# Graph attention with a layer norm: the scores' and V's matmuls of one graph interleaved chunk by chunk

### Which function is being tuned?

```python
output = jnp.einsum('bni,io->bno', feature, weight)          # V
q = jnp.einsum('bni,io->bno', feature, wq)
k = jnp.einsum('bni,io->bno', feature, wk)
alpha = jnp.einsum('bno,bmo->bnm', q, k)
alpha = jnp.maximum(alpha, 0.0) * (graph != 0).astype(alpha.dtype)
alpha = jax.nn.softmax(alpha, axis=1)
gnn = jnp.einsum('bnm,bmo->bno', alpha, output)
x = _layernorm(x + gnn, axis=-1)                              # eps 1e-5, no scale or bias
```

### What was edited?

A new function `both(E)` takes the place of `right(E)` followed by `left(E)` for each graph of a unit but its first, and but the very last graph of all. Chunk by chunk, it issues a 256-column matmul of `right` and then the 384-column matmul of `left` with the same stationary operand. The matmuls, their operands and their number are the same; `right_summed` now rises one matmul before `left_summed`, and `attend(E - 1)` follows both as before. No other engine's program is changed.

```diff
+            def both(E):
+
+                slot, n, q = E // PACK % 3, 0, q_block(E)
+                for i in range(CH):
+                    for data, mov in ((x_hi, moving_hi), (x_hi, moving_lo), (x_lo, moving_hi)):
+                        nodes = data[:, slot, i, E % PACK, :]
+                        narrow = nc.tensor.matmul(vs_psum[:, E % 2, V0 + LEFT:S0 + P], nodes, mov[:, i, 3:q + 1:q - 3, :],
+                                                  start=(n == 0), stop=(n == 3 * CH - 1))
+                        wide = nc.tensor.matmul(vs_psum[:, E % 2, V0:V0 + LEFT], nodes, mov[:, i, 0:3, :],
+                                                start=(n == 0), stop=(n == 3 * CH - 1))
+                        n += 1
+                narrow.then_inc(right_summed, 1)
+                wide.then_inc(left_summed, 1)
+
             def attend(E):
...
                 for e, E in enumerate(here[1:], 1):
                     if e >= 2:
                         pe.wait_ge(v_lo_done, E - 1)
-                    right(E)
                     if E == ELEMENTS - 1:
 
+                        right(E)
                         attend(E - 1)
                         left(E)
                     else:
-                        left(E)
+                        both(E)
                         attend(E - 1)
```

### What does the profiler show before the change?

One profiled execution on the slowest core, in us unless ns is written; L12 is line 12 of the kernel. 1 busy time (PEld: TensorE's weight loads), 2 busy tenths in 40 slices (PEclk: granted clock), 3 DMA queues, 4 the chain that ended last, 5 costly groups with the idle time before them and its releaser, 6 DMA issues.

```text
span 876.6 us, 13883 instructions
## 1 busy us (share of the span) xinstructions
PE 864.2 (99%) x4898; PEld 786.9 (90%) x4898; DVE 706.1 (81%) x1590; ACT 497.2 (57%) x947; POOL 656.1 (75%) x481
## 2 busy tenths in 40 slices
PE   9999999999999999999999999999999999999996
PEld 5879989898998989989899998989989899998996
DVE  3897878888787887878888787887878878788776
ACT  5654655646565474655646565474655646566453
POOL 3998687877878788687887868878787886867531
PEclk9999999999999999999999999999999999999999
DMA  8151533526244261523516244262533616344141
GB/s 311 37 189 53 182 89 122 185 68 197 97 136 129 85 218 59 173 92 120 192 63 199 100 124 142 84 208 69 168 97 108 204 53 202 106 112 154 40 141 49
DMA packets 46869, 113.10 MB, mean 129 GB/s; under 512 B 5200, under 2 KB 5200, under 8 KB 42576
## 3 DMA queue, kind: packets, MB, share of 16 engines
q1 hardware_dynamic: 46800, 112.22, 39.7%
HBM read 78.64 MB, written 33.55 MB: 128 GB/s over the span
## 4 chain that ended last, share of the span: by engine, by line
PE 95%; POOL 4%; DVE 0%; DMA 0%; issue 0%; ACT 0%; POOLq 0%
PE vs_psum L443 29%; PE vs_psum L459 20%; PE vs_psum L434 19%; PE q_psum L434 14%; PE out_psum L476 3%; PE out_psum L471 3%; PE out_psum L479 3%; POOL t_sum L683 1%; POOL t_lo L688 1%; POOL s_lo L699 1%; POOL x_lo L659 1%; PE out_psum L356 0%; PE q_psum L356 0%; DMA wqk_raw<-wqkT 0%; PE q_psum L350 0%; PE out_psum L474 0%
## 5 line engine op out<-in xcount | busy, mean ns | idle before, releaser
L659 POOL TENSOR_TENSOR x_lo<-xT_raw,x_hi 128x1024 fp32r<-128x1024 f32 x62 | 149.3, 2419 | 101.0 <-ACT x_hi L520 79.3
L564 ACT ACTIVATE x_rows<-x_rows,shift,rstd 128x512 f32<-128x512 f32 x127 | 102.0, 815 | 147.3 <-DVE shift L876 144.9
L443 PE MATMUL vs_psum<-moving_hi,x_hi 128*128 128x384 f32 x512 | 171.7, 335 | 0.0
L443 PE MATMUL vs_psum<-moving_lo,x_hi 128*128 128x384 f32 x512 | 171.5, 335 | 0.0
L443 PE MATMUL vs_psum<-moving_hi,x_lo 128*128 128x384 f32 x512 | 171.5, 335 | 0.0
L688 POOL TENSOR_TENSOR t_lo<-t_sum,t_hi 128x1024 fp32r<-128x1024 f32 x62 | 150.6, 2439 | 15.0 <-ACT t_hi L528 15.0
L459 PE MATMUL vs_psum<-moving_hi,x_hi 128*128 128x256 f32 x512 | 143.8, 281 | 1.5 <-DVE moving_lo L894 1.5
L459 PE MATMUL vs_psum<-moving_hi,x_lo 128*128 128x256 f32 x512 | 144.4, 282 | 0.0
L459 PE MATMUL vs_psum<-moving_lo,x_hi 128*128 128x256 f32 x512 | 144.3, 282 | 0.0
L694 POOL TENSOR_TENSOR moving_lo<-tmp,moving_hi 128x512 fp32r<-128x512 f32 (+1 forms) x96 | 119.3, 1262 | 18.2 <-ACT moving_hi L541 18.2
L705 POOL TENSOR_TENSOR rstd<-var_eps,minus_half 128x1 f32<-128x1 f32 x128 | 73.7, 575 | 78.0 <-DVE var_eps L871 78.0
(11 more groups left out here) (120 smaller groups left out, 2039.6 us busy)
## 6 DMA issues: line engine op xcount, KB each, us to landing
xT_raw<-xT SPq DMA_DIRECT2D x32, 1024.0 KB, 5.2
x_rows<-rows SPq DMA_DIRECT2D x128, 256.0 KB, 3.8
y_rows<-x_rows SPq DMA_DIRECT2D x128, 256.0 KB, 2.8
adj<-adjT SPq DMA_DIRECT2D x32, 256.0 KB, 4.5
wqk_raw<-wqkT SPq DMA_DIRECT2D x4, 512.0 KB, 5.5
w_raw<-w SPq DMA_DIRECT2D x1, 1024.0 KB, 10.9
```

The source lines that it names most:

```text
L443: mm = nc.tensor.matmul(vs_psum[:, E % 2, V0:V0 + LEFT], data[:, slot, i, E % PACK, :], mov[:, i, 0:3, :], start=(n == 0), stop=(n == 3 * ...
L564: nc.scalar.activation(x_rows[:, E % RING, :], x_rows[:, E % RING, :], ACT.Identity, bias=shift[:, c:c + 1], scale=rstd[:, c:c + 1]).then_ ...
L659: nc.gpsimd.tensor_tensor(x_lo[:, g % 3, 2 * part:2 * part + 2, :, :], xT_raw[:, 2 * part:2 * part + 2, :, :], f32(x_hi[:, g % 3, 2 * part ...
```

### How fast was the old version?

| | |
|---|---|
| time, median of 3 runs | 878.15 us (877.99 to 878.17) |
| profiled execution | 878.47 us, span 876.6 us |
| granted TensorE clock, mean | 0.998 of full speed |
| PE busy | 864.2 us (99%), 4898 matmuls |
| PE weight loads busy | 786.9 us (90%) |
| DVE (VectorE) busy | 706.1 us (81%) |
| POOL (GpSimd) busy | 656.1 us (75%) |
| ACT (ScalarE) busy | 497.2 us (57%) |
| chain that ended last | PE 95%, POOL 4% |
| all waits of PE that the trace names | 2.1, 1.5, 1.2, 0.7 and 0.7 us, once each |

### What was predicted before the run?

The prediction took TensorE, 99% busy, to bound the kernel. It added 32 us for the stall at the units' starts and 18 us for later waits to 878 us: 928 us, range 898 to 952.

### What happened to the run time?

New time over old: 1.0935, so slower.

The changed kernel takes 959.64 us (median of 5 runs, 959.3 to 961.96) against 878.15 us: a ratio of 1.0935, 95% interval 1.0924 to 1.0947, or 81.5 us more.

A forecast was written before the change was run, and what follows sets the result against it.

The forecast's parts named there:

- The direction: Whole kernel: the change makes it slower, chance 0.91; faster 0.05, within 0.2% 0.04.
- the first wait: At a unit's start, TensorE stalls about 2.1 us for graph 0's probs_lo, held by GpSimd; 15 full units, 32 us.
- the unit's end: Later in a unit, VectorE's wait for GpSimd and a late last t_lo: together about 1.2 us a unit, 18 us.
- a held operation in mid-unit: In mid-unit, VectorE waits for GpSimd, as a graph's slack falls from 3 to about 1 us: about 0.5 us a unit.
- the later product that the forecast watched: At a unit's end, the product reading the last t_lo, 1 us ahead before, would get it up to 1 us late.
- The way to the other side: In TensorE's 2640 matmuls, alternating banks hide roughly 13 ns each, giving back 35 us: about 862 us; chance of faster 0.05.

### Why was the prediction wrong?

**The main cause.** The graphs are walked in units, 15 of them full, with eight graphs each. The change moves the end of a graph's scores about 2 us back, to the end of the graph. VectorE makes `probs_lo` of a unit's first graph (the low part of its softmax, which TensorE's last matmul for that graph reads) only behind the mask of the second graph's scores, and there GpSimd's `t_lo` operation holds it. TensorE then stands still for it, 2.2 us in each full unit, and in 13 of the 15 full units its granted clock was 0.50 in place of 1.00 for about 3.4 us, beginning between 0.1 us ahead of the wait's end and 1.2 us behind it; at the unit's end `t_lo`, an operand of the next unit's products, comes late as well. The turns cost nothing: with the same matmuls in two runs, the scores' run last, the kernel took 960.91 us, and with turns kept but the scores ended in mid graph 887.68 us.

**The account of the 81.5 us**, each term a difference between two timed kernels:

| taken away, one after the other | time, us | worth, us |
|---|---|---|
| nothing (changed kernel) | 959.64 | |
| TensorE's idleness in the wait (filled with matmuls) | 943.53 | 16.1 |
| the wait for `probs_lo` itself (made ahead of the next mask, nothing filled in) | 906.45 | 37.1 |
| the shift and the normalise in the chain to `t_lo` | 888.85 | 17.6 |
| the rest, to the kernel before | 878.15 | 10.7 |

The unit's period tells the same, taken from the starts of the first mask of successive units, 13 full units on end: 52.74 us before, 58.10 changed, 56.83 filled, 54.49 with `probs_lo` first, 53.27 with the shift moved too.

**The direction and the first wait were right.** The forecast was 878 + 32 + 18 = 928 us, in a range of 898 to 952. It said that VectorE's order puts graph 0's `probs_lo` behind graph 1's mask, that it would then be held to the end of a GpSimd operation, and that this would cost 2.1 us in 15 units, 32 us. The trace shows 2.06 us for an operation that took 0.34 us in the last unit, where GpSimd did nothing, and the wait was worth 37.1 us. The traces split this: 35.0 us lie between the first unit's first mask and the last unit's (2.34 us in each full unit, 56.83 - 54.49), and 2.1 us behind it, in the last unit, where the wait is short and the nine filling matmuls take longer than it. Not every VectorE operation is held: `probs_lo` (exps and probs_hi in SBUF) and the shift (mean_var and rstd) took 2.06 and 1.81 us under GpSimd's work, while the mask, with one input in PSUM, took 0.29 us at 275.51 with `x_lo` running since 275.11. From 140 to 480 us of the changed kernel, `probs_lo` took 0.50 to 2.07 us where it began under an `x_lo` or `t_lo` and 0.33 to 0.34 where GpSimd was idle, the shift 1.73 to 2.04 and 0.16; the mask took 0.29 us and `v_lo` 0.68 to 0.69 either way.

**The step that failed is a missing term, the clock: 16.1 us by the filled wait.** The forecast priced the wait as the time that TensorE stands still, 2.1 us in 15 units, and put nothing for what comes behind it: the matmuls there were taken at the speed of the kernel before. That kernel's mean granted clock was 0.998, and TensorE never stood still in its full units. After 2.2 us without work (251.03 to 253.24) the clock was 0.54 over the next 3.6 us, and a pair of matmuls took 0.53 us in place of 0.29. That it is the idleness which does this is shown by putting nine matmuls that do nothing useful into the wait: with them the same delay ended at clock 1.00, and the kernel took 943.53 us in place of 959.64. The 16.1 us is this difference of medians; between the first masks of the first and the last unit the two traces differ by 19.4 us, and the filled kernel pays 1.5 us for its nine matmuls in the last unit. It does not happen each time: two full units had the same wait, with the clock at 1.00 behind it, and are 1.5 us shorter (56.8 against 58.4 us). What tells those two from the others no run here shows.

**The second step that failed, in size: the unit's end, 18 us forecast, 28.3 us measured (906.45 - 878.15).** The forecast gave 0.5 us a unit to a held operation in mid-unit and 0.7 us to `t_lo`; with `probs_lo` ahead of the mask a full unit was still 1.75 us longer than before, of which TensorE lost 0.6 us at the three attention matmuls of the seventh graph, and 1.1 us ahead of the first product that reads `t_lo`. In the kernel before, the shift (a 128 x 1 operation of the layer norm) at the seventh graph began at 255.67 us, 0.12 us ahead of GpSimd's `x_lo`, and took 0.15 us, while the one at the sixth graph was held for 1.81 us without a wait of TensorE. With the scores late the seventh began 0.61 us behind the start of `x_lo` and took 1.81 us, and since ScalarE's normalise (0.82 us) waits for it and stands ahead of exp, V's copy and `t_hi`, the first `t_lo` missed the second product, not the later product that the forecast watched. With shift and normalise moved behind V's copy 17.6 us came back. Of the other 10.7 us about 8 lie in the 15 full units, 0.5 us each (53.27 - 52.74), and 0.4 of this is the later product that waits, as forecast, for the second `t_lo`. What is left lies outside the full units and was not followed up.

**The way to the other side did not show.** The forecast named a gain of 35 us if alternating banks hid the 13 ns that each matmul takes beyond its columns, and a time of about 862 us; its own terms give 852 (878 - 35 + 15 x 0.6), or 870 with the 18 us for the unit's end. The 13 ns are the forecast's estimate. In the kernel before matmuls of 256, 384 and 512 columns follow each other every 119, 173 and 226 ns (1.43 / 12 and 2.08 / 12 us, and 3.17 / 14 us from 224.93 to 228.10); a straight line through the first and the last leaves 12 ns beyond what grows with the columns. With turns none of it is hidden: a pair of 256 and 384 columns still takes 0.29 us at a granted clock of 1.00 (changed kernel, 33.94 to 34.23), as before (0.12 + 0.17).

### What carries over to other kernels?

When a change only reorders the matmuls of an engine that is never idle, ask when each consumer will now get its input, and follow that through the fixed order of the consumer's program: here one operation that stood behind the next graph's mask turned 2 us of lateness into 2.2 us of idleness. Price such a wait with what comes behind it: in this kernel an idle stretch of 2.2 us cost another 1.5 us in 13 of 15 full units, by a granted clock of 0.50 for 3.4 us, and filling it with useless matmuls showed this cost by itself. Where an operation like the shift begins 0.12 us ahead of a long GpSimd operation, do not count that as slack: begun 0.61 us behind its start the shift took 1.81 us in place of 0.15. And a hold that costs nothing at one graph can cost at the next: ask which operation it will fall on once everything has moved.

### What did the runs show of the hardware?

The forecast expected no fall of the granted clock. The first 3.6 us behind the wait for `probs_lo`, in each of the 15 full units of the changed kernel (columns as in the windows above, the granted clock third from the end):

```profile
78.28:81.88 3.60, 3.60 (x17) 3.56 (x18) 2.45 (x2) 0.89 (x2) 2.14 (x1) 0.66 0.47 189
136.58:140.18 3.60, 3.59 (x15) 3.55 (x16) 2.46 (x3) 0.89 (x2) 2.18 (x1) 0.62 0.40 171
194.92:198.52 3.60, 3.60 (x15) 3.56 (x16) 2.46 (x3) 0.89 (x2) 2.18 (x1) 0.58 0.47 193
253.22:256.82 3.60, 3.58 (x14) 3.50 (x14) 2.49 (x3) 0.89 (x2) 2.21 (x1) 0.54 0.49 205
311.65:315.25 3.60, 3.60 (x14) 3.50 (x15) 2.47 (x3) 0.89 (x2) 2.19 (x1) 0.54 0.44 187
369.93:373.53 3.60, 3.57 (x24) 3.53 (x25) 2.50 (x3) 0.89 (x2) 2.22 (x1) 1.00 0.48 200
426.74:430.34 3.60, 3.57 (x15) 3.53 (x16) 2.49 (x3) 0.89 (x2) 2.21 (x1) 0.62 0.45 191
485.07:488.67 3.60, 3.56 (x14) 3.52 (x15) 2.49 (x3) 0.96 (x2) 2.21 (x1) 0.58 0.44 184
543.44:547.04 3.60, 3.60 (x13) 3.50 (x14) 2.45 (x3) 0.89 (x2) 2.17 (x1) 0.53 0.44 187
601.75:605.35 3.60, 3.60 (x14) 3.50 (x15) 2.46 (x3) 0.89 (x2) 2.18 (x1) 0.54 0.45 189
660.02:663.62 3.60, 3.57 (x24) 3.53 (x25) 2.50 (x3) 0.89 (x2) 2.23 (x1) 1.00 0.47 193
716.81:720.41 3.60, 3.57 (x15) 3.53 (x16) 2.49 (x3) 0.89 (x2) 2.22 (x1) 0.63 0.44 187
775.18:778.78 3.60, 3.60 (x15) 3.55 (x16) 2.45 (x3) 0.89 (x2) 2.18 (x1) 0.58 0.44 184
833.48:837.08 3.60, 3.58 (x14) 3.50 (x14) 2.48 (x3) 0.89 (x2) 2.20 (x1) 0.54 0.45 191
891.82:895.42 3.60, 3.60 (x13) 3.51 (x14) 2.46 (x3) 0.89 (x2) 2.18 (x1) 0.53 0.00 0
```

In 13 units the granted clock is 0.53 to 0.66 and 13 to 17 matmuls fit in; in the two at 369.93 and 660.02 it is 1.00 and 24 fit in. Windows of 0.04 us show a stretch at 0.50 in each of the 13 units, 3.38 to 3.42 us long; what drifts is its start. In the first five units it begins 1.2, 0.9, 0.6 and 0.3 us behind the wait's end and then 0.1 us ahead of it; the sixth unit has none, and in the seventh the drift starts again, at 0.9 us. The waits are alike, so something beside the wait's length decides, and that stays open. With the scores' run last and no turns, the same wait (31.5 us in 17 waits) was followed by a clock of 0.50 in 11 of the 15 full units. Waits of about 1 us for `t_lo` did not do it here: the kernel with `probs_lo` first, which has 15 of them (13.4 us, the longest 0.9) and no wait for `probs_lo` in its full units, ran at a mean clock of 0.998.
